# A gated cross-attention and ternary FFN block on one core: x1 through two DRAM tensors, norms on ScalarE, banks of their own for the last output tiles, another order on GpSimd

### What does this kernel compute?

```python
# 2048 rows, D = 512, E = 4 experts of 512 x 512 (one matrix for gate, up and down), H = 2048
h = layernorm(x)
y[e] = (silu(h @ W[e].T) * (h @ W[e].T)) @ W[e].T      # taken where expert(token_id) == e
x1 = x + tanh(g_xattn) * y[expert]

def bit_linear(x, w, b):
    gamma_x = clip(max(abs(x), axis=-1), 1e-5)
    x_dq = clip(round(x * 127 / gamma_x), -128, 127) * gamma_x / 127
    gamma_w = clip(mean(abs(w)), 1e-5)
    w_dq = clip(round(w / gamma_w), -1, 1) * gamma_w
    return x_dq @ w_dq.T + b

n = layernorm(x1)
z = silu(bit_linear(n, gate_w, gate_b)) * bit_linear(n, val_w, val_b)
out = x1 + tanh(g_ffn) * bit_linear(z, out_w, out_b)
```

### What was edited?

- x1 goes to two DRAM tensors: rows 0 to 1023 and rows 1024 to 2047. Units 0 to 7 are scattered to the first, units 8 to 10 to both (rows outside are dropped by the bounds check), units 11 to 18 to the second.
- Eight tiles instead of four are read during the units, once units 0 to 10 are scattered. The ring of x1 rows holds 11 tiles, with eight semaphores; the token comes with the row and is no longer read by itself.
- GpSimd makes the shifts of the first eight tiles during the units, later ones tile by tile; ScalarE does all norms.
- Weight rounds and signs are spread otherwise; GpSimd gathers before it scatters; the order of its work in the FFN is changed.
- The output product of tile 12 stands within the last tile's slot, and tiles 13, 14 and 15 have banks 5, 2 and 3. Of the last tile the second half of z is quantised by VectorE, beside ScalarE's first half, and turned and multiplied first.

```diff
@@ -26,16 +26,16 @@
     QMAX = 127.0
     CEIL = MAGIC * P
     OFF = 2 * N
-    XG, XT, XS = 6, 4, 3
+    XG, XT, XS = 6, 8, 3
     MEAN, RSTD, TOKEN, ROW = D, D + 1, D + 2, D + 3
-    XR = 10
-    EARLY = 4
-    BEFORE_EARLY = 13
+    XR = 11
+    EARLY = 8
+    BOTH = range(EARLY, EARLY + E - 1)
     GAMMA_SLOT = (5, 10, 14)
     PAIRS = 3 * G // 2
     SUMMED = (0, 0, 2, 5, 8, 11, 13, 14, 15, 16, 18, 20, 21, 21, 21, 21, 21, 21, 21)
-    ROUNDED = (0, 0, 0, 0, 0, 0, 2, 4, 6, 8, 8, 10, 12, 14, 16, 18, 20, 20, 20, 22, 24)
-    SIGNED = (0, 0, 0, 0, 0, 0, 1, 3, 5, 7, 8, 9, 11, 13, 15, 17, 19, 20, 20)
+    ROUNDED = (0, 0, 0, 0, 0, 0, 2, 4, 6, 8, 8, 9, 10, 12, 14, 16, 20, 24, 24, 24, 24)
+    SIGNED = (0, 0, 0, 0, 0, 0, 0, 2, 4, 6, 8, 8, 9, 10, 12, 14, 16, 17, 18)
     DVE_SUM = 11
     ACT_SUMS = SUMMED[-1]
     EARLY_SLOT = 15
...
@@ -47,7 +47,8 @@
     x_rows = x.rearrange("b s d -> (b s) d")
     out_rows = out.rearrange("b s d -> (b s) d")
     tok_v = token_ids.rearrange("b (q c) -> (b q) c", c=COLS)
-    x1_rows = nc.dram_tensor("x1_rows", (N, ROW), f32, kind="Internal").ap()
+    x1_low = nc.dram_tensor("x1_low", (EARLY * P, ROW), f32, kind="Internal").ap()
+    x1_high = nc.dram_tensor("x1_high", (N - EARLY * P, ROW), f32, kind="Internal").ap()
 
     ctx = ExitStack()
     with ctx:
...
@@ -141,9 +142,8 @@
         xi = area(D // 2, bf16)
         xiT = area(D, bf16).rearrange("p (b k m) -> p b k m", b=2, m=P)
         sc = area(16 * TILES).rearrange("p (t k) -> p t k", k=16)
-        row_at = area(XT)
         x1_in = area(XR * ROW).rearrange("p (b d) -> p b d", b=XR)
-        x_frees = 4
+        x_frees = 6
         bias_g, bias_v, bias_o = area(H), area(H), area(D)
         g_sb = area(2 * 2 * D).rearrange("p (b d) -> p b d", b=2)
         v_sb = area(2 * 2 * D).rearrange("p (b d) -> p b d", b=2)
...
@@ -176,6 +176,9 @@
                   banks[:, 4:6, :], banks[:, 6:8, :]]
         ring = [banks[:, 6:8, :], banks[:, 0:2, :], banks[:, 2:4, :]]
         o_ps, xn = bank[4], bank[5]
+
+        def o_of(t):
+            return {TILES - 3: bank[5], TILES - 2: bank[2], TILES - 1: bank[3]}.get(t, o_ps)
 
 
         tok_loaded, gates_loaded = sem("tok_loaded"), sem("gates_loaded")
...
@@ -250,17 +250,10 @@
                     sp.wait_ge(scattered[n], 16 * ((count + XS - 1 - n) // XS))
 
             def load_rows(t):
-                if t >= XT:
-                    sp.wait_ge(xn_made, t - XT + 1)
                 if t >= XR:
-                    sp.wait_ge(o_made, t - XR + 1)
-                sp.dma_start(x1_in[:, t % XR, :], x1_rows[t * P:(t + 1) * P, :]).then_inc(x1_loaded[t % XT], 16)
-
-            def load_tokens(t):
-                if t >= XT:
-                    sp.wait_ge(stored[t % 2], 16 * ((t - XT) // 2 + 1))
-                sp.dma_start(row_at[:, t % XT:t % XT + 1], x1_rows[t * P:(t + 1) * P, TOKEN:ROW],
-                             allow_slow_non_contiguous=True).then_inc(row_loaded[t % XT], 16)
+                    sp.wait_ge(stored[(t - XR) % 2], 16 * ((t - XR) // 2 + 1))
+                rows = x1_low[t * P:(t + 1) * P, :] if t < EARLY else x1_high[(t - EARLY) * P:(t - EARLY + 1) * P, :]
+                sp.dma_start(x1_in[:, t % XR, :], rows).then_inc(x1_loaded[t % XT], 16)
 
             def turn_x(t):
                 sp.wait_ge(xi_made, t + 1)
...
@@ -278,10 +271,10 @@
                                        zi[:, half * H // 2:(half + 1) * H // 2]).then_inc(z_turned[half], 16)
 
             sp.wait_ge(signed, x_frees)
-            stored_units(BEFORE_EARLY)
+            stored_units(EARLY)
+            sp.wait_ge(low_scattered, 16 * len(BOTH))
             for t in range(EARLY):
                 load_rows(t)
-                load_tokens(t)
             sp.wait_ge(signed, G)
             sp.dma_start(bias_g, gate_b.partition_broadcast(P)).then_inc(bias_loaded, 16)
             sp.dma_start(bias_v, val_b.partition_broadcast(P)).then_inc(bias_loaded, 16)
...
@@ -289,17 +282,18 @@
             turn_x(0)
             turn_x(1)
             stored_units(UNITS)
-            load_rows(XT)
-            for t in range(TILES + 1):
-                if t + XT + 1 < TILES:
-                    load_rows(t + XT + 1)
+            for t in range(EARLY, XR):
+                load_rows(t)
+            for t in range(TILES):
                 if t >= 1:
                     turn_z(t - 1, 0)
                     turn_z(t - 1, 1)
                 if t + 2 < TILES:
                     turn_x(t + 2)
-                if XT <= t < TILES:
-                    load_tokens(t)
+                if t >= 4 and t + 7 < TILES:
+                    load_rows(t + 7)
+            turn_z(TILES - 1, 1)
+            turn_z(TILES - 1, 0)
             for n in range(2):
                 sp.wait_ge(stored[n], 16 * TILES // 2)
 
...
@@ -335,19 +329,26 @@
                     out=xg[:, j % XG, :], out_offset=None, in_=x_rows,
                     in_offset=bass.IndirectOffsetOnAxis(ap=gather_at[:, j:j + 1], axis=0)).then_inc(gathered[j % XG], 16)
 
+            def scatter_to(j, rows, high, scattered_to):
+                nc.gpsimd.indirect_dma_start(
+                    out=rows, out_offset=bass.IndirectOffsetOnAxis(ap=scatter_at[:, high, j:j + 1], axis=0),
+                    in_=x1_sb[:, j % XS, :], in_offset=None, bounds_check=rows.shape[0] - 1, oob_is_err=False,
+                ).then_inc(scattered_to, 16)
+
             def scatter(j):
+
                 if j == 0:
                     pool.wait_ge(scatter_ready, 1)
-                if j == BEFORE_EARLY:
-                    for t in range(EARLY):
-                        pool.wait_ge(x1_loaded[t], 16)
-                        pool.wait_ge(row_loaded[t], 16)
+                if j == EARLY:
+                    pool.wait_ge(high_ready, 1)
                 pool.wait_ge(named, j + 1)
                 pool.wait_ge(x1_stats, j + 1)
-                nc.gpsimd.indirect_dma_start(
-                    out=x1_rows, out_offset=bass.IndirectOffsetOnAxis(ap=scatter_at[:, j:j + 1], axis=0),
-                    in_=x1_sb[:, j % XS, :], in_offset=None, bounds_check=N - 1, oob_is_err=False,
-                ).then_inc(scattered[j % XS], 16)
+                if j in BOTH:
+                    scatter_to(j, x1_low, 0, low_scattered)
+                if j < EARLY:
+                    scatter_to(j, x1_low, 0, scattered[j % XS])
+                else:
+                    scatter_to(j, x1_high, 1, scattered[j % XS])
 
             eps_adds = [0]
 
...
@@ -365,12 +366,29 @@
                 n = j % 2
                 rstd_of(mean_var[:, n, 1:2], rstd[:, n:n + 1], var_eps[:, 0, n:n + 1], halves[:, 0, 0:1], halves[:, 1, 0:1], rstd_made)
 
-            def tile_rstd(t, count):
-
-                for i in range(count):
-                    pool.wait_ge(x1_loaded[(t + i) % XT], 16 * ((t + i) // XT + 1))
-                of = x1_in[:, t % XR:t % XR + count, RSTD]
+            rstds = [0]
+
+            def tile_rstd(t):
+
+                pool.wait_ge(x1_loaded[t % XT], 16 * (t // XT + 1))
+                of = x1_in[:, t % XR, RSTD:RSTD + 1]
+                rstd_of(of, of, var_eps[:, 1, 0:1], halves[:, 0, 0:1], halves[:, 1, 0:1], tile_rstds)
+                rstds[0] += 1
+                pool.wait_ge(tile_rstds, rstds[0])
+                mean = x1_in[:, t % XR, MEAN:MEAN + 1]
+                nc.gpsimd.tensor_scalar(mean, mean, of, -1.0, ALU.mult, ALU.mult).then_inc(shifts, 1)
+
+            def first_rstds(count):
+
+                for t in range(count):
+                    pool.wait_ge(x1_loaded[t % XT], 16 * (t // XT + 1))
+                of, mean = x1_in[:, 0:count, RSTD], x1_in[:, 0:count, MEAN]
                 rstd_of(of, of, var_eps[:, 1, 0:count], halves[:, 0, 0:count], halves[:, 1, 0:count], tile_rstds)
+                rstds[0] += 1
+                pool.wait_ge(tile_rstds, rstds[0])
+                nc.gpsimd.tensor_tensor(mean, mean, of, ALU.mult).then_inc(shift_step, 1)
+                pool.wait_ge(shift_step, 1)
+                nc.gpsimd.tensor_scalar(mean, mean, one[:, 0:1], -1.0, ALU.mult, ALU.mult).then_inc(shifts, count)
 
             def w_low(p):
                 pool.wait_ge(w_scaled, p - LOW_DVE + 1)
...
@@ -414,10 +434,10 @@
                 if j == UNITS + 1:
                     pool.wait_ge(y_done, UNITS)
                     z_pair(0, 0)
+                if j + 4 < UNITS:
+                    gather(j + 4)
                 if j >= 2:
                     scatter(j - 2)
-                if j + 4 < UNITS:
-                    gather(j + 4)
                 if j < 2:
 
                     pool.wait_ge(h_made, j + 3)
...
@@ -427,7 +447,7 @@
                 if 1 <= j < UNITS + 1:
                     name(j - 1)
                 if j == EARLY_SLOT:
-                    tile_rstd(0, EARLY)
+                    first_rstds(EARLY)
                 if j == UNITS + 1:
                     z_pair(0, 1)
                 for p in rounds[early_rounds:]:
...
@@ -447,40 +467,30 @@
```

(136 more changed lines are left out.)

18 lines of the change are left out of this document (8 added, 10 removed).

### What does the profiler show before the change?

How to read it: one execution, slowest core, us unless ns; L and a number is a source line. 1 busy time by engine, 2 the same in 40 slices (tenths; PEclk the granted TensorE clock), 3 DMA queues, 4 the chain that set the end, 5 groups by cost and what they waited for, 6 DMA issues and landing times.

```text
span 341.4 us, 5309 instructions
## 1 busy us (share of the span) xinstructions
PE 299.8 (88%) x1423; PEld 143.7 (42%) x1438; DVE 263.8 (77%) x506; ACT 213.7 (63%) x266; POOL 230.3 (67%) x248
## 2 busy tenths in 40 slices
PE   1989979999999996999499898999999999998472
PEld 0444435555555553444144343444444444443130
DVE  5889667758888766898696979979799799988510
ACT  4965638878786545563965777656877578856200
POOL 2338534788789728169667878798787977887421
PEclk9999989999999999999989999999999999999897
DMA  6779885656223484304243643546435343433241
GB/s 273 286 234 374 290 309 203 213 189 219 91 74 98 107 264 170 93 7 110 55 85 77 140 91 97 124 108 139 77 96 131 81 109 77 96 87 76 66 101 52
DMA packets 54613, 47.52 MB, mean 139 GB/s; under 512 B 46847, under 2 KB 46847, under 8 KB 52288
## 3 DMA queue, kind: packets, MB, share of 16 engines
q1 hardware_dynamic: 50272, 33.87, 35.6%
q0 software_dynamic: 4320, 13.40, 12.3%
HBM read 28.35 MB, written 9.20 MB: 110 GB/s over the span
## 4 chain that ended last, share of the span: by engine, by line
PE 32%; POOL 24%; issue 13%; DVE 13%; DMA 8%; ACT 6%; SPq 1%; POOLq 1%; ACTq 1%; DVEq 0%
PE banks L533 14%; POOL w_both L398 10%; PE banks L618 6%; ACT w_both L789 4%; POOL raw L393 4%; DMA xg<-w_both 4%; PE banks L607 3%; PE banks L598 3%; POOL w_both L441 3%; DVE raw L1046 3%; PE banks L510 2%; POOL raw L448 2%; DMA xg<-in_x,gather_at 2%; PE banks L515 1%; PE banks L540 1%
## 5 line engine op out<-in xcount | busy, mean ns | idle before, releaser
L533 PE MATMUL banks<-w_both,turned 128*128 x444 | 103.8, 384 | 6.8 <-DVE turned L935 5.1
L398 POOL TENSOR_TENSOR w_both<-raw 128x1024 f32<-128x1024 f32 (+1 forms) x32 | 75.0, 2343 | 1.7 <-ACT raw L808 1.3
L618 PE MATMUL banks<-tern,xg 128*128 128x512 bf16 x248 | 60.7, 385 | 12.8 <-DVE xg L1073 9.5
L789 ACT ACTIVATE w_both<-w_both,magic,raw 128x1024 f32 (+1 forms) x32 | 39.4, 1233 | 44.8 <-DVE raw L1060 44.8
L533 PEld LDWEIGHTS banks<-w_both,turned 128*128 128x128 f16 x444 | 43.8, 99 | 53.5 <-issue 11.5
L598 PE MATMUL banks<-tern,raw 128*128 128x512 bf16 x251 | 60.5, 382 | 4.1 <-DVE raw L1041 3.9
L607 PE MATMUL banks<-tern,raw 128*128 128x512 bf16 x255 | 61.2, 383 | 1.3 <-DVE raw L1033 1.1
L1046 DVE TENSOR_REDUCE raw<-w_both 128x1 f32<-128x1024 f32 x32 | 38.9, 1216 | 20.9 <-POOL w_both L398 20.9
L618 PEld LDWEIGHTS banks<-tern,xg 128*128 (+1 forms) x256 | 25.1, 99 | 45.3 <-issue 18.5
L347 POOL DMA_INDIRECT x_rows<-x_sb,scatter_at x19 | 20.4, 1073 | 34.1 <-DVE x_sb L951 22.6
L1041 DVE SCALAR_TENSOR_TENSOR raw<-banks,raw 128x1024 f32<-128x1024 f32 x32 | 40.8, 1276 | 0.8 <-PE banks L607 0.8
(11 more groups left out here) (114 smaller groups left out, 384.0 us busy)
## 6 DMA issues: line engine op xcount, KB each, us to landing
raw<-x_rows SPq DMA_DIRECT2D x16, 257.5 KB, 3.0
raw<-in_ctx SPq DMA_DIRECT2D x4, 1024.0 KB, 8.1
raw<-in_L_ffn_gate_w SPq DMA_DIRECT2D x4, 1024.0 KB, 9.0
raw<-in_L_ffn_val_w SPq DMA_DIRECT2D x4, 1024.0 KB, 5.7
raw<-in_L_ffn_out_w SPq DMA_DIRECT2D x4, 1024.0 KB, 5.0
raw<-in_L_ffn_gate_b SPq DMA_DIRECT2D x1, 1024.0 KB, 7.0
raw<-in_L_ffn_val_b SPq DMA_DIRECT2D x1, 1024.0 KB, 7.6
xg<-w_both SPq DMA_TRANSPOSE x32, 3.0
```

Source lines behind the costliest of these rows:

```text
L398: nc.gpsimd.tensor_tensor(z[:, t % 2, 2 * D * c:2 * D * c + width], g_sb[:, c, 0:width], v_sb[:, c, 0:width], ALU.mult).then_inc(z_made, 1)
L533: last = nc.tensor.matmul(acc[:, :], a[:, k * P:(k + 1) * P], flat(w[:, bass.ds(e4 + k, 1), :]), start=(k == 0 and i == 0), stop=(k == KD ...
L618: last = nc.tensor.matmul(o_ps, flat(ziT[:, bass.ds(t % 2, 1), k, :]), tern[:, 2 * G + k, :], start=(k == 0), stop=(k == G - 1))
L789: nc.scalar.activation(zq[:, a:b], flat(z[:, bass.ds(t % 2, 1), a:b]), ACT.Identity, scale=flat(sc[:, bass.ds(t, 1), 12:13]), bias=magic[: ...
```

### What were the times without the change?

| quantity | before |
|---|---|
| time, median of 3 runs (range) | 343.44 us (342.23 to 345.41) |
| profiled execution, its own time | 343.1 us |
| its span in the trace | 341.4 us |
| mean granted TensorE clock | 0.979 |
| busy: TensorE | 299.8 us (88%) |
| busy: VectorE | 263.8 us (77%) |
| busy: GpSimd | 230.3 us (67%) |
| busy: ScalarE | 213.7 us (63%) |
| TensorE busy in 160 to 190 us | 23.24 us, clock 0.94 |
| TensorE busy in 280 to 310 us | 29.84 us, clock 1.00 |
| TensorE busy in 310 to 341.4 us | 16.91 us (9.16 + 7.75), clock 0.89 and 0.87 |

### Faster or slower?

New time over old: 0.9405, so faster.

| quantity | before | after |
|---|---|---|
| time, median of 4 runs each (range) | 344.02 us (342.23 to 345.41) | 323.81 us (321.46 to 324.69) |
| ratio of the times, 95% interval | | 0.9405 (0.9333 to 0.9476) |
| profiled execution, its own time | 343.1 us | 321.46 us |
| its span in the trace | 341.4 us | 319.7 us |
| mean granted TensorE clock | 0.979 | 0.993 |

The change makes the kernel 20 us faster, 5.9%; 333.4 us was forecast. Each engine works as long as before, within 3 us, TensorE 5.8 us less. Of the 21.7 us between the two profiled executions, 15.9 us are idle time of TensorE that went away (41.6 us before, 25.7 us after). The other 5.8 us are busy time: 4.7 of them lie in stretches where TensorE waited and part of the matmuls behind the wait ran at the lower clock (2.0 us up to the x1 of unit 3, 1.5 us at the change of stage, 1.2 us in the tail).

What follows compares the result with a forecast made beforehand. The prediction took TensorE as the bound, with gains only where it stands still: at the change of stage and after the last tile. 343.4 - 3 - 7.5 + 0.5 = 333.4 us, 8 times in 10 within 329.5 to 338.

Steps and rivals of the forecast that it cites:

- Units: Units stage: three more scatters, about 1 us of GpSimd each, and more norms on ScalarE; 0.5 us lost.
- FFN: FFN stage: TensorE has hardly any idle time between tiles, so no gain was counted there.
- Change of stage: From units to FFN: early shifts remove ScalarE's 5.92 us wait for tile 3's norm; 3 us gained at TensorE.
- slow restart: Change of stage: after idling 3.88 us TensorE restarts at 0.32 us a matmul.
- Tail: After the last tile: own banks let tiles 13 and 14 fill TensorE's 5.62 us idle time; 7.5 us gained.
- last transposes: Tail: held back by tile 13 until 323.87; with own banks they start near 321 and end near 324.
- output buffers: Tail: the two buffers may hold the last finish to about 327.3; a store issues in 1 us, lands in 2.8.

### Why was the prediction right in direction and wrong in size?

The prediction said 333.4 us (329.5 to 338); the kernel takes 323.8. Faster was right, the size was half: 10 us forecast, 20 measured. The main cause of the measured outcome is that TensorE waits less in every stage: its idle time fell by 15.9 us, from 41.6 to 25.7, and with the waits went part of the matmuls that ran at 1.2 GHz behind them, most of another 5.8 us. Outside the tail, where the single output bank held it up, it had waited for work that stood behind something less urgent on another engine. The prediction had looked for waits in two stages of four, and had no term for the clock.

- **Units, forecast 0.5 us lost, measured 7.5 us gained.** This step failed by the most, 8.0 us. The prediction took the units as a stage in which only costs could be added (three more scatters, more norms on ScalarE). But VectorE had waited 4.10 us for a gather with a ready product behind it, and GpSimd 6.77 us for tile reads; TensorE idled 2.06 and 3.23 us behind these, and after the first ran 12 matmuls in 4.45 us instead of 2.75. Part of the change, the statistics that VectorE now takes behind the norm of a unit instead of ahead of its product, isn't in the diff as printed and had no term either. With the unit statistics and the order of gather and scatter both put back, the stage took 116.25 us, against 109.64 with the change and 117.18 before; put back alone they cost 1.3 and 2.7 us. Half of those 6.6 us, 3.4 us, is a stall beside the eight early tile reads that the kernel before, with its four later ones, did not have. A wait for the reads of 3.9 us cost nothing when it was put back alone; with the old spread of rounds and signs, which alone cost 1.6 us, a wait of 3.8 us cost 2.9 us more. The extra scatters cost nothing that shows, though no run took them out. The parts are not additive, so their costs can't be summed to the 7.5 us.
- **FFN, forecast no gain, measured 4.0 us gained.** This step failed too: that TensorE has "hardly any idle time" between tiles was wrong. A tile took 10.62 us and needs 10.25, 0.37 us that looks like nothing in one tile and is 4.0 us in eleven. GpSimd added the bias of the previous tile, 1.1 us, before the product of z that VectorE waited for. With bias and shift put back to their old places the stretch took 118.86 us instead of 112.77, and the kernel 328.08 us.
- **Change of stage, forecast 3 us, measured 4.4 us.** The mechanism was right: with the shift of tile 3 made late again, and its norm behind the silu, 4.3 us of it were lost. The term was too small. TensorE's idle time fell by 2.9 us, which is the 3 us forecast; the other 1.5 us are matmuls that had run at the lower clock behind the wait (granted 0.50 from 170 to 173 us). The prediction had seen the slow restart and gave it no term.
- **Tail, forecast 7.5 us, measured 5.9 us.** The mechanism was right: with one bank again the end came 8.5 us later. The term was too large because the last transposes ended near 310.8 us, 2.6 us later in this kernel's time than forecast (324 less the 15.8 us gained up to there is 308.2). They began as forecast: the first was issued at 305.60 us, and 321 less 15.8 is 305.2. But the pair took 5.2 us and not 3. The prediction had read 2.96 us for two transposes off the trace as their whole time, and that is the issuing of both: the first landed within 3.3 us of its issue, the second, issued at 306.93 us, after 3.9. The start could have been earlier still, since VectorE waits 1.56 us for the transpose of tile 14, behind GpSimd's last product of z, before it can write the last integers. The output buffers were foreseen as a bound of the last finish and are not: the finish of tile 14 waited 3.59 us for a store, but the last one waited 0.90 us for its product. The 5.9 us also need the full clock at the very end. In two later runs with the same tail the 16 matmuls of the last tile took 5.2 and 5.3 us instead of 3.85, and the tail 30.7 and 30.8 us instead of 29.2.

The sum: -0.1 + 7.5 + 4.4 + 4.0 + 5.9 = 21.7 us between the two profiled executions, 20.2 between the medians. Of the 11.7 us that the forecast was short, 8.0 are the units, 4.0 the FFN and 1.4 the change of stage, less 1.6 in the tail and 0.1 at the start.

Of the clock: after some of the idle stretches the matmuls of 128x512 follow one another at 0.43 us (weight loads at 170.60, 171.03, 171.46 us in the kernel before), otherwise at 0.214 us, the granted levels of 1.2 and 2.4 GHz. The Trainium skill, page "TensorE: Matmul & The Clock Gate", section "Back-to-back issue gap", gives N/1.2 ns at the lower level and N/2.4 + 2.5 ns at the higher for a matmul by itself, 427 and 216 ns for 512 columns. The trace agrees with both within 3 ns, here in a stream of weight loads and matmuls. For such a stream the same section gives about 131 ns at 512 columns; the 48 matmuls of a tile took 214 ns each, and the measurement decides. A wait can so cost about twice its length, as the one near 44 us did (2.2 us idle, 2.0 us slower matmuls). The mean clock was 0.979 in the profiled execution before and 0.993 in that after; the other three executions after had 0.983 to 0.988.

### What carries over to other kernels?

- Before costing a change, list every wait of the limiting engine, stage by stage, and follow each back through the in-order queues until an operation appears that nobody needed yet; 0.37 us in a slot that repeats eleven times is worth as much as a visible gap of 4 us.
- In an in-order queue, work that waits for a DMA belongs behind all that is ready, and a consumer on another engine should have finished items ahead of it. Where the signs were to be two pairs behind the rounds at the unit of the wait, a wait of 4 us on GpSimd cost 0.0 us here, and 2.9 us where they were one pair behind.
- Put reorderings back in pairs as well as alone. Here two that cost 1.3 and 2.7 us alone cost 6.6 us together, and each alone would have been called unimportant. Then look where the pair loses it: half of the 6.6 us was a stall that the kernel before didn't have.

### What did the runs show of the hardware that was not expected?

A gather issued 2 us earlier (37.03 instead of 39.00 us) beside 1 MB weight loads was there at the same time, 44.2 us. With the earlier issue and the old place of the statistics it was waited for until 43.26 us, with the later issue and the old place until 43.98 us: two microseconds at the issue were worth 0.7 us or nothing at the landing. A gather issued at 102.90 us, while eight reads of 257.5 KB were being issued, was waited for until 108.32 us. That the DMA engines' load is the reason was read from the traces and not isolated by a run.

The granted clock doesn't follow from the length of the last wait alone. After 2.06 us of idling it fell to 0.50 near 47 us in the kernel before; after 3.23 us near 134 us it stayed at 1.00. In the changed kernel TensorE idled 2.12 us ahead of the last tile and did its 16 matmuls in 3.85 us at 1.00; with statistics and gather put back it idled 2.15 us there and took 5.31 us at a mean of 0.68. What decides it is open.
